# Bias products in four groups of 128 columns, maxima issued first on GpSimd, and query and key parts stored once and repeated by the reads

## What was changed

Stores: each item's three parts go to DRAM in one transfer, each part once. Reads: the operand of a quad is put together by three transfers for the queries and four for the keys, which read some parts again. The order of the six groups is another one. The bias products leave out the column of the last relative position, which is zero (the others are taken relative to it, and the DRAM rows are zeroed at the start), so a tile has 128 columns and four fit a bank. GpSimd issues the maxima's transfers before the second of its three low-part subtractions, and before all attention stores.

```diff
-Q_PART_AT = {0: (0, 1, 3), 1: (3, 2, 2), 2: (4, 1, 1)}
-K_PART_AT = {0: (2, 1, 3), 1: (1, 4, 2), 2: (0, 1, 1)}
+Q_PARTS = (0, 1, 2, 0, 1, 0)
+K_PARTS = (0, 1, 0, 1, 0, 2)
+Q_RUNS = ((0, 0, 3), (3, 0, 2), (5, 0, 1))
+K_RUNS = ((0, 0, 2), (2, 0, 2), (4, 0, 1), (5, 2, 1))
+OPS_DMAS = 16 * (len(Q_RUNS) + len(K_RUNS))
-PARTS_DMAS = 3 * 16
+PARTS_DMAS = 16
-    parts_d = dram("qk_parts", [NB, 3, KT, GROUPS * HD, 8, L], BF16)
+    parts_d = dram("qk_parts", [NB, 3, KT, 3 * HD, 8, L], BF16)
-        bias_sb = sb("bias_sb", [P, 2, HI // 2, NREL], F32)
+        bias_sb = sb("bias_sb", [P, 2, HI // 2, P], F32)
-        tri = sb("tri", [P, NREL], F32)
+        tri = sb("tri", [P, P], F32)
-        rel_ops = sb("rel_ops", [KROWS, NREL], BF16)
+        rel_ops = sb("rel_ops", [KROWS, P], BF16)
...
-        E_AT = spread([1, 1, 2, 2, 1], 11)
-        E_SIZES = [3, 3, 2, 2, 2, 2, 2]
+        E_AT = spread([1, 1, 1, 1], 11)
+        E_SIZES = [4, 4, 4, 4]
...
@@ store_parts (SP)
-                dst = parts_d[s.b + 1, X, s.mt].rearrange("(g d) h l -> (d h) g l", g=GROUPS)
                 sp.wait_ge(S("mid_done"), s.item0 + c + 1)
-                for part, (g0, step, cnt_) in (Q_PART_AT if X == 0 else K_PART_AT).items():
-                    if part == 2:
-                        sp.wait_ge(S("low_done"), s.item0 + c + 1)
-                    to = dst[:, g0:g0 + (cnt_ - 1) * step + 1:step]
-                    sp.dma_start(to, parts[:, k, part].unsqueeze(1).to_broadcast([P, cnt_, L])).then_inc(S(f"parts_out{k}"), 16)
+                sp.wait_ge(S("low_done"), s.item0 + c + 1)
+                sp.dma_start(parts_d[s.b + 1, X, s.mt].rearrange("(t d) h l -> (d h) t l", t=3),
+                             parts[:, k]).then_inc(S(f"parts_out{k}"), 16)
@@ emit (SP), the reads of a quad
-                    sp.dma_start(opsq[0:KROWS, s.p0q], parts_d[s.p0b, 0, mt, :, h0:h0 + QH]).then_inc(S(f"ops{s.p0q}"), 16)
-                    for k in range(2):
-                        sp.dma_start(opsk[0:KROWS, s.p0q, k], parts_d[s.p0b, 1 + k, mt, :, h0:h0 + QH]).then_inc(S(f"ops{s.p0q}"), 16)
+                    for g, t, n in Q_RUNS:
+                        rows = slice(g * HD, (g + n) * HD)
+                        sp.dma_start(opsq[rows, s.p0q], parts_d[s.p0b, 0, mt, t * HD:(t + n) * HD, h0:h0 + QH]).then_inc(S(f"ops{s.p0q}"), 16)
+                    for g, t, n in K_RUNS:
+                        rows = slice(g * HD, (g + n) * HD)
+                        sp.dma_start(opsk[rows, s.p0q].rearrange("r k h l -> r k (h l)"),
+                                     parts_d[s.p0b, 1:3, mt, t * HD:(t + n) * HD, h0:h0 + QH].rearrange("k r h l -> r k (h l)")).then_inc(S(f"ops{s.p0q}"), 16)
@@ emit (SP), the store of the bias rows
-                        sp.dma_start(bias_d[s.p0q % 2, hs].rearrange("h p c -> p h c")[:, :, 0:NREL],
+                        sp.dma_start(bias_d[s.p0q % 2, hs].rearrange("h p c -> p h c")[:, :, 0:P],
                                      bias_sb[:, half]).then_inc(S(f"bias_out{half}"), 16)
@@ emit (GpSimd)
                     for c in range(3):
-                        if c == 2 and s.p1:
+                        if c == 1 and s.p1:
                             store_maxima(s)
                         split_low(s, c)
                 spread_rows(s)
-                if s.oproj:
-                    store_attention(s, (2, 3))
                 if s.p1 and not s.proj:
                     store_maxima(s)
                 if s.oproj:
-                    store_attention(s, (4, 5))
+                    store_attention(s, (2, 3, 4, 5))
@@ bias (TensorE; the same on DVE, which reads e[:, 0:1] and e)
-                        mm = pe.matmul(bank[to, c * NREL:(c + 1) * NREL], q[:, h * L + rows.start:h * L + rows.stop],
+                        mm = pe.matmul(bank[to, c * P:(c + 1) * P], q[:, h * L + rows.start:h * L + rows.stop],
                                        rel_ops[:], start=True, stop=True)
```

More of the change, by code:

```diff
@@ L139, in build @@
         relp = sb("relp", [HD, 3, NREL], BF16)
-        rel_ops = sb("rel_ops", [KROWS, NREL], BF16)
+        rel_ops = sb("rel_ops", [KROWS, P], BF16)
+        assert NREL == P + 1
         dump = sb("dump", [P, 2, 2 * P], BF16)
@@ L256, in build @@
         FILLS = FILL_E + len(E_SIZES)
-        assert FILLS % 3 == 0 and E_ENDS[-1] == HI and max(E_SIZES) * NREL <= 512
+        assert FILLS % 3 == 0 and E_ENDS[-1] == HI and max(E_SIZES) * P <= 512
         PV_LAST_AT, OT_AT, TURN_AT, NORM_AT = 1, 2, 4, 5
@@ L455, in after @@
                     sp.wait_ge(S("rel_split"), 1)
[L456 to L459, removed]
+                    for g, part in enumerate(K_PARTS):
+                        sp.dma_start(rel_ops[g * HD:(g + 1) * HD, :], relp[:, part, 0:P]).then_inc(S("rel_in"), 16)
                 if 0 <= n - ZERO_AT < len(BIAS_RUNS):
@@ L589, in _ @@
             g.affine_select(out=tri[:], in_=tri[:], compare_op=ALU.is_ge, fill=0.0, base=P - 1,
-                            pattern=[[-1, NREL]], channel_multiplier=-1).then_inc(S("tri_done"), 1)
+                            pattern=[[-1, P]], channel_multiplier=-1).then_inc(S("tri_done"), 1)
             g.memset(zeros, 0.0).then_inc(S("zeros_done"), 1)
@@ L780, in bias @@
                 if g == 0:
-                    pe.wait_ge(S(f"ops{s.p0q}"), 48 * (s.p0b + 1))
+                    pe.wait_ge(S(f"ops{s.p0q}"), OPS_DMAS * (s.p0b + 1))
                     if not s.p1:
@@ L1388, in bias @@
                         wait(dve, S(f"bias_out{half}"), 16 * (s.G + 3))
-                    e = FB[(FILL_E + g) % 3][:, c * NREL:(c + 1) * NREL]
+                    e = FB[(FILL_E + g) % 3][:, c * P:(c + 1) * P]
                     v.scalar_tensor_tensor(bias_sb[:, half, k], tri[:], e[:, 0:1], e, ALU.mult, ALU.add).then_inc(S("e_done"), 1)
```

## The computation

```python
xn = layernorm(x)                          # x: 16 x 512 x 256, f32
q, k, v = split(xn @ Wqkv.T + bqkv)        # 16 heads of 16
scores = (q / 4) @ k.T
rel = clip(j - i, -64, 64) + 64            # 129 relative positions
bias = take_along_axis((q / 4) @ rel_pe.T, rel)
s = softmax(scores + bias) @ v @ Wo.T + bo
g = silu(xn + mlp_shared(xn) + top2_of_16_experts(xn))
out = x + s * g
```

## The kernel as it stood

| | us |
|---|---|
| median of 3 runs | 2186.51 (2181.73 to 2188.04) |
| the profiled execution | 2195.46, its span 2193.7 |
| PE / DVE / ACT / POOL busy | 1850.4 / 1598.2 / 909.2 / 719.7 |
| DMA, whole span | 481.72 MB in 504263 packets |

### One profiled run, no edit

One profiled execution on the slowest core, in us unless ns is written; L12 is line 12 of the kernel. 1 busy time (PEld: TensorE's weight loads), 2 busy tenths in 40 slices (PEclk: granted clock), 3 DMA queues, 4 the chain that ended last, 5 costly groups with the idle time before them and its releaser, 6 DMA issues.

```text
span 2193.7 us, 46361 instructions
## 1 busy us (share of the span) xinstructions
PE 1850.4 (84%) x13796; PEld 1176.0 (54%) x13797; DVE 1598.2 (73%) x5890; ACT 909.2 (41%) x1958; POOL 719.7 (33%) x1043
## 2 busy tenths in 40 slices
PE   4517899999999999998999989899998588888765
PEld 2303555555555555555555555555555466666554
DVE  6887888788887888887788888788874233333777
ACT  2202444444444444444444444444445233333333
POOL 2201222223222233222223322222332444443776
PEclk8657999999999999999999999899999799999999
DMA  9948899888988988897898988789881655556887
GB/s 312 333 111 214 223 245 234 235 234 232 243 232 226 247 235 248 226 241 208 221 246 241 244 227 232 207 231 251 232 218 39 211 153 166 165 152 158 240 253 217
DMA packets 504263, 481.72 MB, mean 220 GB/s; under 512 B 42146, under 2 KB 473586, under 8 KB 504066
## 3 DMA queue, kind: packets, MB, share of 16 engines
q1 hardware_dynamic: 447938, 408.02, 67.7%
q0 software_dynamic: 28448, 44.76, 7.9%
q10 hardware_dynamic: 27680, 26.52, 3.9%
HBM read 278.64 MB, written 199.89 MB: 218 GB/s over the span
## 4 chain that ended last, share of the span: by engine, by line
PE 48%; DVE 20%; DMA 12%; issue 12%; POOL 6%; SPq 1%; ACT 1%; DVEq 0%; POOLq 0%; ACTq 0%
PE bank L775 9%; PE bank L747 7%; PE bank L801 7%; DMA kept<-mrow 7%; PE bank L951 6%; DVE dump L1379 5%; PE bank L751 4%; PE bank L962 3%; DMA arena<-expert_out,idx 3%; DVE mrest L1378 3%; PE bank L824 2%; DVE columns L1400 2%; DVE bias_sb L1391 2%; PE bank L943 2%; PE bank L750 2%
## 5 line engine op out<-in xcount | busy, mean ns | idle before, releaser
L1114 ACT ACTIVATE kept<-bank 128x512 f32<-128x512 f32 x1024 | 607.1, 597 | 809.2 <-PE bank L751 797.4
L1378 DVE TENSOR_REDUCE mrest<-bank 128x1 f32<-128x256 f32 x1024 | 431.0, 421 | 193.2 <-PE bank L775 130.7
L1379 DVE CUSTOM_DVE_ANT_0 dump<-bank,arena 128x256 bf16<-128x256 f32 x1024 | 424.8, 415 | 0.0
L775 PE MATMUL bank<-kept 96*128 96x128 bf16 (+4 forms) x3072 | 372.7, 264 | 12.5 <-DVE mwin L1379 11.8
L747 PE MATMUL bank<-ident,arena 128*128 128x128 f32 x1536 | 354.0, 285 | 0.9 <-ACT kept L1114 0.9
L1391 DVE SCALAR_TENSOR_TENSOR bias_sb<-tri,bank 128x129 f32<-128x129 f32 x1024 | 286.1, 348 | 60.1 <-PE bank L790 58.9
L603 POOL TENSOR_TENSOR parts<-columns,parts 128x512 bf16<-128x512 f32 x96 | 111.5, 1162 | 628.5 <-DVE parts L1402 628.2
L747 PEld LDWEIGHTS bank<-ident,arena 128*128 128x128 f32 x1536 | 193.5, 142 | 205.4 <-issue 110.5
L775 PEld LDWEIGHTS bank<-kept 96*128 96x128 bf16 (+1 forms) x3072 | 196.8, 102 | 180.0 <-issue 116.4
L750 PE MATMUL bank<-kept 98*128 98x64 bf16 (+3 forms) x1024 | 282.2, 276 | 0.0
L751 PE MATMUL bank<-kept 98*128 98x448 bf16 (+3 forms) x1024 | 281.8, 275 | 0.0
(11 more groups left out here) (148 smaller groups left out, 2662.5 us busy)
## 6 DMA issues: line engine op xcount, KB each, us to landing
arena<-bias_rows SPq DMA_DIRECT2D x128, 768.0 KB, 9.1
kept<-qk_parts SPq DMA_DIRECT2D x192, 384.0 KB, 7.7
bias_rows<-bias_sb SPq DMA_DIRECT2D x128, 516.0 KB
qk_parts<-parts SPq DMA_DIRECT2D x96, 384.0 KB
qk_parts<-parts SPq DMA_DIRECT2D x96, 256.0 KB
expert_out<-arena SPq DMA_DIRECT2D x144, 128.0 KB
arena<-bias_rows SPq DMA_DIRECT2D x256, 64.0 KB, 8.8
qk_parts<-parts SPq DMA_DIRECT2D x96, 128.0 KB
```

The costliest lines, as they stand in the source:

```text
L775: mm = pe.matmul(bank[to, c0:c0 + m], q[:, h, rows], k[:, X, h, j0:j0 + m], start=True, stop=True)
L1114: a.activation(probs[:, J % 2, h], ST[un % 2][:, :], ACT.Exp).then_inc(S("exp_done"), 1)
L1378: v.tensor_reduce(mrest[:, un:un + 1], FB[un % 3][:, EPITCH:L], AX.X, ALU.max)
L1379: v.tensor_tensor_reduce(dump[:, un % 2, 0:EPITCH], FB[un % 3][:, 0:EPITCH], win[:, s.p1q, window_at(un), 0:EPITCH], 1.0, -3.4028234663852 ...
```

## A guess before measuring

PE was taken to set attention's pace, with 80.7 us idle from 400 to 1500 us. Gains of 24 + 17 + 6 = 47 us in 46 steps became 65 for 64, cut to 48 for DVE: 2139 us, range 2105 to 2174.

## On the chip

New time over old: 1.0116, so slower.

The changed kernel took 2213.76 us (median of 4 runs, 2204.56 to 2214.59) against 2184.12 us for the kernel before: a ratio of 1.0116, 95% interval 1.009 to 1.0142. It is 1.2% slower; 2139 us was forecast. The profiled execution took 2204.56 us, its span is 2202.8 us. The two profiled executions lie only 9.1 us apart where the medians lie 29.6 us apart, so the traces show less of the loss than the times do.

A forecast was written before the change was run, and what follows sets the result against it.

The forecast's parts named there:

- PE and its weight loads stop for bias tiles twice a step.: Attention, 400 to 1500 us: PE said to stop 92 times for DVE's bias tiles, 35.9 us on the matmuls alone.
- Four groups of four let PE run ahead of DVE, and two thirds of 35.9 us are won.: Attention's bias products: PE up to twelve tiles ahead of DVE instead of six to eight, winning 24 us in 46 steps.
- The maxima leave earlier, and half of 34.3 us is won.: PE's waits for row maxima: transfers no longer behind a 1.16 us subtraction or attention stores, winning 17 us in 46 steps.
- Parts stored once: 37 MB less, and 6 us in 46 steps.: Part stores: three of six copies dropped, 37 MB of 482 MB; shorter transfers off PE's path win 6 us.
- The four further reads cost SP 2.5 us and land in time.: Operand reads: four more issues a step, about 2.5 us of SP, landing well before slot 11.
- The way to the other side: windows late, 2200 us.: Seven reads delay window loads 2.5 us, maxima start late, a third of steps' DVE waits grow 1 us; slower 0.04.
- The range of 2105 to 2174 us, 0.91 for faster.: Whole kernel: 2139 us predicted within that range; chances faster 0.91, within 0.3% 0.05, slower 0.04.

## Review

### Why the prediction was wrong

**The main cause.** Issuing the row maxima first on GpSimd moved GpSimd's second low-part subtraction (1.16 us, 128x512 from SBUF) onto the third of DVE's three splits in each splitting step (every second step, in which queries and keys are split into parts), and DVE's operation is held up by about as long: its subtraction took 1.89 us instead of 0.69 in the step looked at, 27 of the 96 subtractions are so long, and DVE's three split operations took 182.4 us instead of 148.2 us over the kernel. With one wait that keeps the two apart, and all else as in the change, the kernel took 2173.53 us, ratio 0.9915 (0.9893 to 0.9937), against 1.0116 for the change; that is 2.0%, some 44 us. With GpSimd's order put back alone the ratio was 0.9983 (0.9957 to 1.0008), and the order alone in the kernel before made it 2.3% slower, 2248.57 us against 2196.22 us beside it. Of the 3.3% between the ratio that was forecast, 0.978, and the measured 1.0116 the collision is thus 1.3 to 2.0%; the rest is taken up in the steps below. The Trainium skill, in "SBUF — State Buffer", section "Who interferes with whom", says that a DVE instruction with two SBUF inputs contends with a GpSimd instruction that reads SBUF, that casts can contend as well, and that the loser is blocked fully. The trace agrees on the size: 1.20 us more beside a GpSimd operation of 1.17 us, and no more than the usual 0.27 us a tile where DVE reads a bank. Why DVE is the loser, though its record starts 0.16 us before GpSimd's, is not shown.

**From 34 us of DVE to the time.** Taking the collision away gave back 1.3% (29 us, by the order put back) or 2.0% (44 us, by the wait). With seven groups of bias products the delay goes straight into the tail of the step: PE's waits for bias tiles from 400 to 1500 us are 59.1 us with the order alone, instead of 35.9 us. In the changed kernel it comes out at the head, the start, of the next step: there PE waits for the maxima and then 26.8 us in all for banks that still hold bias tiles, and the steps behind the splitting ones are 1.54 and 2.01 us longer. With the order put back those 26.8 us are gone. The granted clock falls as well: 0.69 and then 0.50 (1.2 GHz) at the head at 687 us, where the kernel before has 1.00. Dummy transposes in those pauses, 24 in each step behind a splitting one, brought the changed kernel to 2188.83 us (2196.22 us for the kernel before beside it), ratio 0.9963, although DVE's splits stayed at 182.6 us. The page "TensorE: Matmul & The Clock Gate" of the Trainium skill, section "HAM oscillation", describes how waits between bursts of matmuls bring the clock down, so that the next burst starts at half of it; the trace agrees for three of the five heads looked at.

The falls of the clock are not the collision's alone. From 400 to 1500 us the clock stood at half for 41.0 us in the kernel before, 75.1 us in the changed one, 58.0 us with GpSimd's order put back, 41.0 us with the extra wait, and 81.9 us with the groups of four alone, where DVE's splits take their usual 148.3 us. How much of the collision's price goes through the clock is not shown.

Step by step:

- *PE and its weight loads stop for bias tiles twice a step.* Misread. The waits of the weight loads and of the matmuls are the same stops, 46 in all, two in each splitting step and none in the others.
- *Four groups of four let PE run ahead of DVE, and two thirds of 35.9 us are won.* The first half is right: no bias product waits any more. The second failed, as PE then came to the next head sooner and stood there: beside the maxima, for which it waited 58.3 us instead of 34.3 us with the groups as the only change. The waits for bias tiles and for maxima together fell from 70.2 to 58.3 us, and still the kernel became 0.9% slower, 2217.11 us against 2196.22 us beside it. The clock was at half for 40.9 us more, which by an estimate (half of the work lost in that time) costs up to 20 us in 46 steps, more than the 12 us won. I had counted a wait that ended, not asked what PE, coming sooner, would meet, and set nothing down for the clock.
- *The maxima leave earlier, and half of 34.3 us is won.* They do leave earlier: GpSimd now waits for them 43 times instead of 11. In kernels alike but for the order the wait fell about as forecast: from 54.9 to 35.9 us with all the rest of the change, and from 34.3 to 22.9 us without it. But the groups of four put some 24 us on top (34.3 to 58.3 us as the only change), so that 35.9 us are left. That "the maxima no longer stand behind a 1.16 us subtraction" also meant that the subtraction now stands behind them, and where it would land was never looked up; the collision was a term put at nothing. This is the step that turned the sign.
- *Parts stored once: 37 MB less, and 6 us in 46 steps.* The bytes were right (481.72 to 443.46 MB). The reading of DVE's 39.1 us as a wait for windows is not borne out: 2.9 us are left, but the groups of four alone, with the stores as before, brought them to 15.3 us, and the rest of the change with seven groups left 17.9 us. The term was mis-sized. Between two kernels that differ in the parts alone the ratio is 0.9983 / 1.0087 = 0.990 with groups of four; with seven groups and the maxima first, where the tiles also went from 129 to 128 columns, it is 1.0080 / 1.0228 = 0.986. So the single store is worth 1.0 to 1.4%, 22 to 31 us, not 8. Through which waits it comes is not shown.
- *The four further reads cost SP 2.5 us and land in time.* Right: in the steps looked at the seven took SP 5.41 us and the three 2.77 us, and PE waited for them for 0.6 us in all from 400 to 1500 us.
- *The way to the other side: windows late, 2200 us.* The time was near and the mechanism wrong: DVE's waits there shrank.
- *The range of 2105 to 2174 us, 0.91 for faster.* It rested on waits alone. The kernel without the collision, 0.9915, comes out on the forecast side, but with under half of the gain of 2.2%.

What stays open: why DVE is the one held up in the collision, and what the clock costs in the groups' own 0.9%, for which there is an estimate alone, as no run filled the pauses of that kernel.

### What to carry to other kernels

Before an operation is moved ahead on GpSimd, look at what is thereby pushed back, and at what DVE does at that moment: here GpSimd's subtractions on SBUF cost nothing beside DVE work that reads banks, and 2.0% of the time beside its SBUF casts and subtractions. A wait of PE that deeper buffering ends can come back at the next thing PE meets, as it did here; where it moves to matters, because pauses that fall together cost a second time here through the granted clock. When an untouched operation has a higher mean after a change, look at its shortest, median and longest before anything else.

### What the runs showed that was not expected

- One extra wait on GpSimd (32 times in the kernel) and later stores made the changed kernel 2.0% faster.
- Dummy matmuls made it 1.5% faster, with the true work and DVE's delays unchanged.
- The groups of four alone shortened PE's waits for bias tiles and maxima by 12 us from 400 to 1500 us and doubled its time at half clock there (41.0 to 81.9 us), and the kernel became slower.
- The DVE operation that is hit changes with the schedule: the subtraction in the changed kernel (1033 ns mean, from 692), the last cast in the order-only kernel (717 ns, from 427). The sum of the delay, 30 to 34 us for 32 steps, is close to one GpSimd operation of 1.16 us a step each time.
- A reordering that shortens the wait at which it aims (34.3 to 22.9 us for the maxima) can still be the most harmful part of a change, 2.3% alone.
